# One program for three graph convolutions, gate logits computed in the preceding stage's tail, a first expert split by quarters, and relation counts loaded in 112-row transfers

## The edit

The diff does four things.

1. The three `conv` blocks become one block `convs` with semaphores that count on through the layers. The messages of the next layer wait only for the rows of this one; the extremes that give the shift of its `exp` are taken between the last `share` products. In the sums, denominators and numerators are taken out of PSUM by halves, the numerators by ScalarE, and the next round waits for that and no longer for the finished `h`; `up(0)` and `up(1)` wait for the first halves of `h` only. The slow path behind the `wide` flag is rewritten for this and lies behind the same kind of flag as before.
2. `logits_tensor` at the head of six stages is gone. Each stage ahead of one with gates computes the logits in its tail, tile by tile, into PSUM bank 7 (`gate_logits`), and its input transposes use two banks in place of three.
3. In the three expert stages with split halves, the first expert's weights and `x` are split by quarters of 512 columns, the low parts both by VectorE, and the first product waits quarter by quarter.
4. The relation counts are loaded in 40 transfers of 112 and 13 rows in place of 20 of 125 rows, with a semaphore for each relation, and the units run relation by relation.

```diff
-def conv(nc, b, t, layer, slot, loaded, loads, load_next):
+def convs(nc, b, t, stages, next_gate=None):
...
+                def sums(c, part, s, h):
+                    at = part * D + c * 128
+                    last = pe.matmul(PS[:, sum_place(c, part, h), 0:HALF], EE[:, s, at:at + 128],
+                                     b.CT[:, s, half(h)], start=(s == 0), stop=(s == TILES - 1))
...
-            for c in range(2, K):
-                pe.wait_ge(S["h"], c - 1)
-                for part in range(2):
-                    for s in range(TILES):
-                        sums(c, part, s)
-            pe.wait_ge(S["h"], K)
+                for c in range(2, K):
+                    for h in range(2):
+                        pe.wait_ge(*L.at("den", 2 * (c - 2) + h + 1))
+                        pe.wait_ge(*L.at("num", 2 * (c - 2) + h + 1))
+                        for part in range(2):
+                            for s in range(TILES):
+                                sums(c, part, s, h)
+                pe.wait_ge(L.loaded, L.loads)
...
+                share(3)
+                if following:
+                    turn_extremes(following)
+                    spread_extremes(following)
+                    share(4)
...
+def gate_logits(pe, b, S, gate, m, ready="pre_columns"):
+
+    if m == 0:
+        pe.wait_ge(gate.loaded, gate.loads)
+    pe.wait_ge(S[ready], m + 1)
+    accumulate(pe, b.psum[0:P, GATE_BANK, m * gate.n:(m + 1) * gate.n],
+               [(tile_of(b.XT, k, m), gate.weights[:, k, :]) for k in range(K)])
...
+    def split_first_high(self, act, b, S, W):
+
+        for k in range(K):
+            act.activation(self.w[0][:, 0, k * D:(k + 1) * D], W[:, k * D:(k + 1) * D], ACT.Copy
+                           ).then_inc(S["first_w_high"], 1)
+            act.activation(self.x[0][:, k, 0:NODES], b.XT[:, k, 0:NODES], ACT.Copy).then_inc(S["x_high"], 1)
...
+        for k in range(K):
+            dve.wait_ge(S["first_w_high"], k + 1)
+            dve.tensor_tensor(self.w[1][:, 0, k * D:(k + 1) * D], W[:, k * D:(k + 1) * D],
+                              self.w[0][:, 0, k * D:(k + 1) * D].bitcast(F32), ALU.subtract).then_inc(S["first_w_low"], 1)
+            dve.wait_ge(S["x_high"], k + 1)
+            dve.tensor_tensor(self.x[1][:, k, 0:NODES], b.XT[:, k, 0:NODES], self.x[0][:, k, 0:NODES].bitcast(F32),
+                              ALU.subtract).then_inc(S["x_low"], 1)
...
     if end == E * TILES:
         for m in (TILES - 2, TILES - 1):
 
-            pe.wait_ge(S["pre_columns"], m - 2)
+            pe.wait_ge(S["pre_columns"], m - 1)
             input_turn(pe, b, S, m, expert_turn_bank(m))
+            if next_gate and m == TILES - 2:
+                for done in range(m):
+                    gate_logits(pe, b, S, next_gate, done)
+        if next_gate:
+            for m in (TILES - 2, TILES - 1):
+                gate_logits(pe, b, S, next_gate, m)
...
-                        sp.dma_start(C2[:, r, m, first:end], b.relations_dram[r, :, k, at:at + end - first]
-                                     ).then_inc(b.relations_loaded, 16)
+                        for rows in (slice(0, 112), slice(112, P)):
+                            sp.dma_start(C2[rows, r, m, first:end], b.relations_dram[r, rows, k, at:at + end - first]
+                                         ).then_inc(b.relations_loaded[r], 16)
...
-            logits_tensor(pe, b, S, gate, 2)
...
-            pe.wait_ge(b.relations_loaded, 2 * 16 * len(PIECES))
             pe.wait_ge(b.relations_padded, 1)
 
-            pe.wait_ge(S["gated_0"], TILES)
-            pe.wait_ge(S["gated_1"], TILES)
             for n in range(UNITS):
-                c, r, h = n // 4, n // 2 % 2, n % 2
+                r, c, h = n // 8, n // 2 % 4, n % 2
+                if n % 8 == 0:
+                    pe.wait_ge(b.relations_loaded[r], 2 * 16 * len(PIECES))
+                    pe.wait_ge(S[f"gated_{r}"], TILES)
...
-    for n in range(3):
-        run(conv, n, *own(n))
+    run(convs, [own(n) for n in range(3)], gate_of(3, 9))
```

More of the change, by code:

```diff
@@ L674, in load_lora @@
     return 7
-def conv(nc, b, t, layer, slot, loaded, loads, load_next):
-    S = Semaphores(nc, b.part)
+def convs(nc, b, t, stages, next_gate=None):
+    LAYERS = len(stages)
     PS = b.psum
[L684 to L691, removed]
     M = b.sb("messages", [P, TILES, D])
@@ L712, in conv @@
-    mT = by_feature[:, K * NODES:2 * K * NODES].rearrange("p (k n) -> p k n", k=K)
+    WIDE_RANGE = 60.0
+    mT = hT[:, :, 0:NODES]
     row, no_edge = H2T[:, 0, :], H2T[:, 1, :]
     own_e = H2T[:, 2:2 + K, :]
-    own = [H2T[:, 2 + K, n * K:(n + 1) * K] for n in range(4)]
+    own = [H2T[:, 2 + K, n * K:(n + 1) * K] for n in range(3)]
     row_counts = b.counts_dram[:, :].rearrange("p (m n) -> m p n", m=TILES)
-    def own_max_sync(sp):
-        sp.wait_ge(S["wide"], 1)
-        flag = sp.value_load(wide[0:1, 0:1], min_val=0, max_val=1)
+    PER_LAYER = {
+        "messages": TILES, "ext": 4, "ext_tile": 3, "ext_turned": 1, "ext_all": 2, "ext_everywhere": 1, "shift": 2,
+        "wide": 2, "weights": TILES, "weighted": TILES, "own_done": 1, "denominators": 2 * K, "numerators": 2 * K,
+        "den": 2 * K, "inverse": 2 * K, "num": 2 * K, "agg": 2 * K, "h": 2 * K, "up": TILES, "up_out": TILES,
+        "mid_nmr": TILES, "mid_norm": TILES, "mid_turned": TILES, "hidden": 2 * K * TILES, "down": TILES,
+        "x_rows": TILES, "x_turned": TILES, "x_columns": TILES, "share": TILES, "share_out": TILES, "cw_in": 16}
@@ new lines, in convs, with __init__, at @@
+    A = Semaphores(nc, f"{b.part}_all")
+    class Layer:
+        def __init__(self, layer):
+            slot, self.loaded, self.loads, self.load_next = stages[layer]
+            self.layer, self.slot = layer, slot
+            self.S = Semaphores(nc, f"{b.part}_{layer}")
+            W, V = b.W[slot], b.V[slot]
+            self.w1 = W[:, 0:K * D2].rearrange("p (k n) -> p k n", k=K)
+            self.w2 = W[:, K * D2:].rearrange("p (k n) -> p k n", k=2 * K)
+            self.b1, self.b2 = V[0:P, 0:D2], V[0:P, D2:D2 + D]
+            self.cb = self.lng = V[0:P, D2 + D:D2 + 2 * D]
+            self.lnb = V[0:P, D2 + 2 * D:D2 + 3 * D]
+            self.cols = column_vectors(b, slot, [("g", 2 * K), ("b", 2 * K)])
+            self.temperature = b.temperatures[0:P, layer:layer + 1]
+            self.wide = wide[:, layer:layer + 1]
+            self.keep = keep[:, layer:layer + 1]
+            self.before = None
+        def at(self, name, n):
+            return A[name], self.layer * PER_LAYER[name] + n
@@ L721, in own_max_sync, with sum_place, half @@
+    layers = [Layer(n) for n in range(LAYERS)]
+    for before, after in zip(layers, layers[1:]):
+        after.before = before
+    def sum_place(c, part, h):
+        return 4 * (c % 2) + 2 * part + h
+    def half(h):
+        return slice(h * HALF, (h + 1) * HALF)
+    def own_max_sync(sp, L):
+        S = L.S
+        sp.wait_ge(*L.at("wide", 2))
+        flag = sp.value_load(L.wide[0:1, 0:1], min_val=0, max_val=1)
         with sp.If(flag):
@@ L784, in _ @@
         def _(sp):
[L785 to L796, removed]
@@ L797, in _ @@
-            load_next(sp)
-            own_max_sync(sp)
+            for L in layers:
+                S = L.S
+                if L.before:
+                    sp.wait_ge(*L.before.at("share", TILES))
+                else:
+                    sp.dma_start(b.counts_dram[:, :], b.total.rearrange("p m n -> p (m n)")).then_inc(b.total_stored, 16)
+                sp.dma_start(cw[:, :, :], t["L0_gnn_cw"][L.layer * D:(L.layer + 1) * D, :].rearrange(
+                    "(k p) n -> p k n", p=128)).then_inc(A["cw_in"], 16)
+                if L.before:
+                    sp.wait_ge(*L.before.at("x_rows", TILES))
+                else:
+                    sp.wait_ge(S["first_counts"], len(PIECES))
+                    for n, c in enumerate((b.first_counts, b.second_counts)):
+                        sp.dma_start(b.relations_dram[n], c).then_inc(b.relations_stored, 16)
+                    sp.wait_ge(b.relations_stored, 32)
+                    load_conv_rows(sp, b, t, L.slot, L.loaded, L.layer)
+                    sp.wait_ge(b.total_stored, 16)
+                    sp.wait_ge(b.mixed_stored, 16)
+                L.load_next(sp)
+                own_max_sync(sp, L)
@@ L800, in _ @@
         @block.gpsimd
         def _(pool):
[L803 to L809, removed]
+            for L in layers:
+                messages_pool(pool, L)
+                if L.layer == 0:
+                    for m, first, end, k, at in PIECES:
+                        pool.tensor_tensor(b.first_counts[:, k, at:at + end - first], b.total[:, m, first:end],
+                                           b.second_counts[:, k, at:at + end - first], ALU.subtract
+                                           ).then_inc(L.S["first_counts"], 1)
@@ L829, in _ @@
[L829 to L855, removed]
```

(140 more changed lines are left out.)

490 lines of the change are left out of this document (293 added, 197 removed).

## The program it belongs to

```python
def genconv(x, src, dst, t, w1, b1, lg, lb, w2, b2):
    m = relu(x[src]) + 1e-7
    z = m * t
    e = exp(z - segment_max(z, dst)[dst])
    agg = segment_sum(e / (segment_sum(e, dst)[dst] + 1e-16) * m, dst)
    return relu(ln((agg + x) @ w1 + b1, lg, lb)) @ w2 + b2

x1 = genconv(x, ...)                              # L0 graph: three layers in a chain
x2 = x1 + relu(ln(genconv(x1, ...)))
x3 = x2 + relu(ln(genconv(x2, ...)))
out = concatenate([x1, x2, x3], axis=1) @ cw + cb

x += L0_gnn(ln(x)); x += L0_ffn(ln(x))   # 8 experts, softmax gates less a learned threshold
x += L1_gnn(ln(x)); x += L1_ffn(ln(x))   # 2 attention layers; 8 experts, 8 Sinkhorn rounds
x += L2_gnn(ln(x)); x += L2_ffn(ln(x))   # 2 relation layers, sigmoid gates per relation; top-2 experts
x += L3_gnn(ln(x)); x += L3_ffn(ln(x))   # isomorphism layer; 4 low-rank experts with thresholds
```

## Where the time went without the edit

| | value |
|---|---|
| median of three runs | 1950.77 us |
| profiled execution, its own time | 1947.75 us |
| span in the profile | 1946.0 us |
| TensorE matmul (PE) busy | 1745.9 us, 90% |
| TensorE weight load (PEld) busy | 1198.5 us, 62% |
| VectorE (DVE) busy | 896.8 us, 46% |
| ScalarE (ACT) busy | 461.3 us, 24% |
| GpSimd (POOL) busy | 279.5 us, 14% |
| mean granted TensorE clock | 0.939 of full speed |

### Its profile

The page is one execution under the profiler, slowest core; times in us unless marked ns, Lnnn a source line. Parts: engine busy times, 40 slices in busy tenths (PEclk is TensorE's granted clock), DMA queues, the critical chain, the costliest instruction groups (busy, mean ns, idle before and its releaser), DMA issues. The chain is left out here.

```text
span 1946.0 us, 21726 instructions
## 1 busy us (share of the span) xinstructions
PE 1745.9 (90%) x8779; PEld 1198.5 (62%) x8779; DVE 896.8 (46%) x1905; ACT 461.3 (24%) x786; POOL 279.5 (14%) x193
## 2 busy tenths in 40 slices
PE   6999997898898999898988688849999999998897
PEld 4766675544644644777866486638775556544794
DVE  6766475543536536464253425364741102367411
ACT  0211123041041041222155226432211111121320
POOL 0000003001001000232233124312210000212130
PEclk9999998999999999899999799968998989889899
DMA  4568656502100200330200200002204010102200
GB/s 165 218 260 299 241 221 239 198 16 79 57 0 24 85 1 0 98 125 14 90 1 2 87 1 1 1 1 65 92 5 131 0 55 0 49 1 92 71 17 27
DMA packets 43258, 152.20 MB, mean 78 GB/s; under 512 B 5240, under 2 KB 8624, under 8 KB 38050
## 3 DMA queue, kind: packets, MB, share of 16 engines
q1 hardware_dynamic: 41710, 149.22, 21.4%
q10 hardware_dynamic: 1448, 1.59, 0.2%
HBM read 140.30 MB, written 10.50 MB: 77 GB/s over the span
## 5 line engine op out<-in xcount | busy, mean ns | idle before, releaser
L434 PE MATMUL PS<-hot_src,hot_dst 125*125 125x447 bf16 (+4 forms) x1600 | 225.3, 300 | 18.4 <-DVE hot_src L265 18.4
L434 PEld LDWEIGHTS PS<-hot_src,hot_dst 125*125 125x125 bf16 x1600 | 185.2, 138 | 73.0 <-DVE hot_src L265 20.9
L1172 POOL TENSOR_TENSOR part_w_low<-all_W,part_w_high 128x2048 fp32r<-128x2048 f32 x22 | 103.5, 4707 | 392.5 <-ACT part_w_high L1167 392.5
L61 PE MATMUL PS<-part_w_high,part_x_high 128*128 128x512 f32 (+1 forms) x400 | 153.5, 384 | 4.8 <-DVE all_X L1123 2.3
L946 PE MATMUL PS<-all_CT,art_weights_and_weighted 125*128 125x313 f32 x480 | 139.7, 455 | 14.2 <-DVE part_h_columns L855 10.8
L61 PE MATMUL PS<-part_w_low,part_x_high 128*128 128x512 f32 (+1 forms) x400 | 151.3, 378 | 0.0
L61 PE MATMUL PS<-part_w_high,part_x_low 128*128 128x512 f32 (+1 forms) x400 | 150.5, 376 | 0.0
L946 PEld LDWEIGHTS PS<-all_CT,art_weights_and_weighted 125*128 125x128 f32 x480 | 97.1, 204 | 55.6 <-DVE part_h_columns L855 12.3
L804 POOL TENSOR_SCALAR part_messages<-all_XN 125x512 f32<-125x512 f32 x15 | 28.4, 1920 | 599.2 <-POOLq L2605 599.2
L61 PE MATMUL PS<-all_W,part_h_columns 128*125 128x512 f32 x240 | 106.9, 601 | 7.3 <-DVE part_h_columns L855 3.7
L61 PE MATMUL PS<-all_W,part_hidden_columns 128*125 128x512 f32 x240 | 105.0, 592 | 0.0
(11 more groups left out here) (366 smaller groups left out, 2828.7 us busy)
## 6 DMA issues: line engine op xcount, KB each, us to landing
all_W<-in_basis SPq DMA_DIRECT2D x32, 2048.0 KB, 8.2
all_W<-in_L_gnn_mw SPq DMA_DIRECT2D x6, 2048.0 KB, 11.9
all_W<-in_L_ffn_W_exp SPq DMA_DIRECT2D x8, 1024.0 KB, 5.4
all_W<-in_L_ffn_experts SPq DMA_DIRECT2D x8, 1024.0 KB, 6.6
all_W<-in_lora_fc SPq DMA_DIRECT2D x8, 1024.0 KB, 9.5
mixed_dram<-all_W SPq DMA_DIRECT2D x2, 2048.0 KB, 15.8
all_W<-mixed_dram SPq DMA_DIRECT2D x2, 2048.0 KB, 11.3
relations_dram<-all_V SPq DMA_DIRECT2D x2, 1691.9 KB
```

Source lines behind the costliest of these rows:

```text
L61: last = pe.matmul(out, lhsT, rhs, start=(n == 0), stop=(n == len(pairs) - 1))
L434: return pe.matmul(PS[0:P, bank, at:at + end - first], hot_dst[:, slot, m * P:(m + 1) * P], hot_src[:, slot, first:end], start=(c == first ...
L1172: pool.tensor_tensor(self.w[1][:, e % 2, :], W[:, (e % 4) * K * D:(e % 4 + 1) * K * D], self.w[0][:, e % 2, :].bitcast(F32), ALU.subtract) ...
```

## A guess before measuring

TensorE, busy in 90% of the span, was taken as the bound, so only its idle time could be won. Convolutions 22, logits 27 and relation counts 2 us sum to 51 us; less 4 us gave 1904 us, range 1888 to 1926 us.

## Measured

New time over old: 0.9753, so faster.

Measured side by side, the kernel took 1899.5 us (median of four runs, 1897.6 to 1903.63) against 1948.18 us for the kernel before (four runs, 1944.79 to 1951.82). The ratio is 0.9753, with a 95% interval of 0.9725 to 0.978: 48 us less, and the forecast was 1904 us. The profiled execution has a span of 1901.9 us, against 1946.0 us.

The account below looks back on a forecast made before the run.

Parts of the forecast that it names:

- Convolutions, 22 us forecast: In the three convolution layers: 11 us between layers, 7 us between rounds of sums, 3.7 us before up products; together 22 us.
- 9.7 us won in place of 11 us: Between one convolution layer's last share product and the next layer's sums: gap of 6.0 us shrinks to about 0.5 us, twice.
- The 3.6 us between the two rounds of sums: In the convolutions: the wait for h between the rounds goes away in layers 1 and 2, 7 us.
- The wait ahead of the first up product, put at 3.7 us for two layers: In convolution layers 1 and 2: this wait goes away too, 3.7 us; layer 0 wins nothing, awaiting a weight transfer.
- The logits, 4.5 us in each of six stages, 27 us: At six stage heads: logits take 8.5 us there; moving them to tails wins 4.5 us per stage, 27 us.
- The step that says that they fill gaps between transposes: In the stage tails: logits fill gaps between transposes, but the last tile's 1.7 us stays and some delay the last transpose.
- The first expert by quarters, nothing beyond the 4.5 us: At expert heads: quarter splits, paced by VectorE at about 6 us for the whole product, add nothing beyond the logits' 4.5 us.
- The Sinkhorn stage, counted as one of six: In the Sinkhorn expert stage: counted among the six stages that each win 4.5 us from moving the logits.
- 4 us off for VectorE and ScalarE getting in each other's way: Over the whole kernel: 4 us taken off the summed win for this interference and a slightly lower clock.
- Relation counts, 4.5 us kept and 2 us more: In the relation counts' stage: the split by relation keeps the stage's 4.5 us and wins half the 4.7 us wait, 2 us.
- The clock as the way to no gain: On TensorE: granted 0.91 instead of 0.94, its 1746 us of work grow by 57 us, time about 1956 us; no-change chance 0.03.

## Looking back

### Why the prediction was right, and where a step of it missed

The time was forecast at 1904 us and measured at 1899.5 us. The main cause of the outcome is idle time of TensorE taken out between and inside the three convolution layers, together with the full clock that its matmuls keep when it doesn't idle: with the three layers put back as three programs alone, the kernel took 1928.6 us, where the kernel before took 1952.1 us beside it; by the ratios that is 27 of the 48 us. Undone one at a time, the convolutions, the logits in the tails, the split by quarters and the relation transfers with their order cost 27, 17, 12 and 9 us, each with 7 to 8 us of doubt. That is 65 us together, more than the 48 us won, because the parts overlap: logits, first split and relation transfers run side by side at the heads of the stages. With the split whole again, the passage from the convolutions to the first expert product takes 24.2 us, longer than the 21.6 us of before, so without the quarters the logits' win there would be gone as well.

**Convolutions, 22 us forecast.** The waits named were the right ones, and the total too small. From the first block's start to the end of layer 2's last share product the change brought 26.8 us. From the last transposes of one layer to the sums of the next it was 13.4 and 13.5 us and is 8.6 us, 9.7 us won in place of 11 us. The 3.6 us between the two rounds of sums are gone in layers 1 and 2. Layer 0 won nothing, since its up product waits for a weight transfer (3.56 us idle before, 8.36 us after, start at 378.2 and 377.8 us). Two terms were mis-sized. The wait ahead of the first up product, put at 3.7 us for two layers, shrank by only 0.4 us in each (1.87 to 1.50 us). And the sum had no term for the clock. The sums of layer 2 before and of layer 2 after:

```profile
631.80 22.91 PE L946 MATMUL PS<-all_CT,art_weights_and_weighted 125*128 125x313 f32 x80 [1.10 <-ACT art_weights_and_weighted L903]
658.30 23.07 PE L946 MATMUL PS<-all_CT,art_weights_and_weighted 125*128 125x313 f32 x80 [3.60 <-DVE part_h_columns L855]
```

```profile
611.56 42.34 PE L1029 MATMUL PS<-all_CT,art_weights_and_weighted 125*128 125x313 f32 x160
```

And the views by stretch of layer 1, its two rounds before, the second round cut in two, and both rounds after:

```profile
478.90:503.20 24.30, 24.21 (x80) 16.74 (x80) 6.59 (x7) 3.17 (x5) 5.38 (x3) 0.88 0.62 235
502.90:531.00 28.10, 24.26 (x82) 16.58 (x80) 21.67 (x14) 0.00 (x0) 0.00 (x0) 0.88 0.00 0
```

```profile
506.80:510.00 3.20, 3.20 (x6) 2.16 (x7) 3.17 (x2) 0.00 (x0) 0.00 (x0) 0.50 0.00 0
512.00:530.70 18.70, 18.70 (x71) 13.06 (x69) 12.64 (x8) 0.00 (x0) 0.00 (x0) 1.00 0.00 0
```

```profile
473.50:515.80 42.30, 42.30 (x161) 30.05 (x159) 27.32 (x32) 3.43 (x8) 0.00 (x0) 1.00 0.42 156
```

The third number from the end is the granted clock, as a share of 2.4 GHz. Before, TensorE had been all but idle for 6 us and idle for 3.6 us ahead of the rounds of layer 1; each round began at 0.50, which is 1.2 GHz, and went on at 1.00, 0.88 on average. In layer 2 the average was 0.93 over each round. After, it was 1.00 throughout. The sums of layers 1 and 2 went from 51.8 and 49.6 us to 42.3 us each, 16.7 us together, of which 7.2 us was idle time and 9.5 us was the clock. A run that put only the wait for the finished `h` back lost 14 us (8 to 20 us), and its timeline shows both parts: two gaps of 3.92 us, and two rounds behind them that took 23.03 and 24.33 us where the rounds without a gap took 21.27 us. By the Trainium skill, "TensorE: Matmul & The Clock Gate", Part 1, TensorE starts cold at 1.2 GHz and reaches 2.4 GHz after sustained work; the levels 0.50 and 1.00 in these rows agree. Not every gap costs clock, though. In layer 0 of the kernel before, the same wait of 3.60 us was followed by a round at 1.00:

```profile
353.28 21.39 PE L946 MATMUL PS<-all_CT,art_weights_and_weighted 125*128 125x313 f32 x80 [3.60 <-DVE part_h_columns L855]
```

What decides between the two isn't shown by these runs.

**The logits, 4.5 us in each of six stages, 27 us.** Near in the sum, uneven in its parts. Put back at the heads they make the six passages from stage to stage 24.5 us longer: 4.4 us into the first experts, 4.3 us into the Sinkhorn experts, 4.2 us into relation 1, 1.0 us into relation 2, 7.4 us into the top-2 experts and 3.3 us into the last experts. The step that says that they fill gaps between transposes failed in the tail of relation 1, ahead of relation 2. There 20 transposes ran back to back in 2.3 us, and with logits between them the tail grew from 4.9 to 11.6 us, by all of the 6.7 us that the logits take at that head. The kernel as a whole lost 17 us with the logits at the heads and not 24.5 us, mainly because the Sinkhorn stage was faster then.

**The first expert by quarters, nothing beyond the 4.5 us.** In the three passages where the logits left the head and the split became one by quarters, 5.0, 4.4 and 4.0 us were won against before, so the 4.5 us a stage held for the two together. The price of going without was not in the forecast: with the split whole again the kernel lost 12 us, 7.9 us in the first expert stage and 4.6 us in the last, and TensorE sat up to 10.6 us until GpSimd had the low part.

**The Sinkhorn stage, counted as one of six.** This step failed. The 4.4 us were won on the way into the stage and more than lost inside it: from its first column sums to the transposes of its tail it took 130.2 us before and 137.2 us after. With the logits gone from its head, the first Sinkhorn round fell on the moment at which GpSimd splits the second expert's weights (4.50 us), and VectorE's multiply of 125x40 elements took 4.18 us instead of 0.20 us. TensorE sat idle for 4.4 us, and the product behind it ran at 1.2 GHz, a clock of 0.50, and took 5.3 us, against 2.85 us at 1.00 in the run with GpSimd held back:

```profile
1298.00:1305.30 7.30, 7.30 (x23) 6.15 (x24) 0.99 (x5) 0.00 (x0) 0.00 (x0) 0.50 0.47 144
```

With GpSimd held back until the third round this stretch took 128.1 us and the kernel 1895.3 us. The forecast had taken 4 us off for VectorE and ScalarE getting in each other's way; the pair that did was VectorE and GpSimd. This agrees with the Trainium skill, "SBUF — State Buffer", section "Who interferes with whom": a `tensor_tensor` with both inputs in SBUF contends with GpSimd's reads, and the later one waits until the first is through. Here the multiply came second and ended 0.05 us after GpSimd's subtraction.

**Relation counts, 4.5 us kept and 2 us more.** The way into relation 1 shrank by 8.9 us where 6.5 us were forecast: the logits' 8.4 us and the whole wait of 4.7 us went, not half of it, the tail grew by 3.2 us, and the root product behind it got some 1 us slower. With transfers of 125 rows and the old order of the units put back, relation 1 lost 7.2 us and the kernel 9 us; TensorE then had 5.9 us to wait although two units ran first. The transfers of 125 rows were complete 31 to 32 us after the block started in both kernels that have them, whether TensorE was through with its root product after 20 or after 27.5 us. In the changed kernel it never waited for them.

**The clock as the way to no gain** did not come: the mean granted clock rose from 0.939 to 0.945. More work in less time cost no clock here; fewer gaps gave some back. (The price given for it is off: 57 us on top of 1904 us is 1961 us, not 1956 us.)

That the total came within 5 us is in part luck. The convolutions won 5 us more than forecast, because 9.5 us of clock were missing from the sum and the up waits and the steps between the layers were put 4.3 us too high. The stage with the Sinkhorn rounds lost 7 us that the sum didn't have, against 4 us taken off for other reasons.

### What to carry to other kernels

Price a gap on TensorE as the gap plus the slow matmuls that can follow it: here 3.9 us of idle time cost 5.7 and 7.0 us, while one gap of 3.6 us cost nothing more than itself. When small matmuls are moved into a tail, look for the idle time that they are to fill there, tile by tile; without it they cost as much as at the head. And when a head gets shorter, list what ran behind it: the splits, transfers and GpSimd work that were hidden become the new path, and may meet VectorE at another moment.

### What the runs showed of the hardware

The small multiply on VectorE that took 4.18 us beside a GpSimd subtraction is the largest surprise, and the kernel before had such a one too, unnoticed, at a place where TensorE had work:

```profile
1322.94 2.10 DVE L1374 TENSOR_TENSOR part_column_scaled<-part_balanced,part_column_factor 125x40 f32<-125x40 f32 x1
```

Reciprocals of VectorE that fell beside the same GpSimd work kept their 0.2 us. Issue of the relation transfers on SyncE took 1.10 us (median) for 125 rows and 0.39 us for 112 or 13 rows, so 40 of them were issued in 16.97 us and 20 in 20.96 us:

```profile
L1842 SPq DMA_DIRECT2D relation_counts<-relations_dram x20: 282/1096/1673, 1456.1 to 1476.0; - x20
```

```profile
L1988 SPq DMA_DIRECT2D relation_counts<-relations_dram x40: 303/392/444, 1433.1 to 1449.7; - x40
```

In the first 16 us they also moved more, at 127 to 191 GB/s against 91 to 119 GB/s for the 125-row form; with that form put back in the changed kernel it was 93 to 119 GB/s again. The mean busy share of the 16 DMA engines was 0.52 to 0.71 with 112 and 13 rows and 0.28 to 0.34 with 125 rows. The Trainium skill, "DMA: Bandwidth & Descriptors", section "Why a DMA increments its semaphore by 16 and not by 1", says that a transfer is spread over the largest number of engines, at most 16, that divides the slowest dimension of both its sides, which here is the rows. An estimate by that rule is 5 engines for 125 rows, 16 for 112 and 13 for 13. The rates and shares point the same way (5 of 16 is 0.31), though no run varied the rows alone.
